# GpSimd waits, at every eighth indirect transfer, until all that it has begun have landed

## The chip, the cores and the metric

The kernel runs on one core of one Trainium2 chip. The metric is device time in microseconds (us), lower is better. Profiles are of one execution; times besides are medians of several.

## What is computed

One transformer layer on 2,048 tokens of 128 features, in float32: an attention block of an unusual kind, and then a mixture of experts. In the part that matters here, each token is normalised, a router gives it 8 of 64 experts with weights, every expert is a small gated network (128 to 88 to 128), and the weighted outputs are added to the token. Cut to that part:

```
x = x + attention(layernorm(x))            # 2048 x 128
h = layernorm(x)
scores = sigmoid(h @ gate_w.T)             # 64 experts, 8 groups, the best 4 groups stay
topk_idx = top_k(masked scores + bias, 8)
topk_w = 2.5 * scores[topk_idx] / sum(scores[topk_idx])
routed = sum over the 8 of  topk_w * ((silu(h @ Wg[e].T) * (h @ Wu[e].T)) @ Wd[e].T)
out = x + routed + shared_expert(h)
```

## The kernel before

The tokens are worked in four chunks of 512 (four tiles of 128 rows each). The attention stages of the chunks overlap, and the routing of a chunk follows its attention. What an expert has to do is sorted into slots: two arrays in device memory (`slots_d[0]`, `slots_d[1]`; `slot_rows` in the profile), one for each half of the tokens, of 16,384 rows of 128 floats each. Each expert owns whole pages of 128 slots in each half.

GpSimd (POOL in the profile) does the sorting by indirect DMAs, each of which moves 128 rows of 512 bytes (64 KB) to or from places that a column of `rows8` gives:

- The **scatter** (line 97): when VectorE has the slot numbers of a chunk ready (`rows_ready`, written at line 1220), POOL issues 32 indirect transfers (4 tiles, 8 experts per token) from `xn2` into the slots. Four chunks make 128 transfers. The semaphore `slots_filled[h]` counts those of a half; SyncE (SP) starts to load a half's slots when all 64 have landed.
- The **tile stage**: 64 groups of 512 slots (32 for each half) go through SP's load (line 378, into a ring of 8 in `kbd`), transposes, matmuls with the expert's weights (lines 585, 604, 615, 624), and SP's store back into the slots (line 382). A counter, `groups_stored`, follows the stores.
- The **gather** (line 420): 128 indirect transfers bring the expert outputs of a token back, 4 tiles for one rank of expert at a time. Before each four, POOL waits until the groups concerned are stored. The rows land in a ring of 32 (`back`, which is `vbd` in the profile; its semaphores `back_in` count four transfers each), and from the 33rd on each gather waits until VectorE has used the row 32 places back (`added`).
- The **adds** (line 518): VectorE multiplies each gathered tile with its weights and adds it to `x`, in the order of the gathers, four at a time as `back_in` allows. In the tile stage they stand between its other work at a fixed rate, 7 for 3 groups. When the last adds are done, SP stores the output tiles (line 403).

All of it is written out by hand: each engine has its own program, in a fixed order, and engines meet by semaphores. Nothing on POOL comes between the transfers but such waits. POOL's program behind its early set-up is: scatter of chunks 0 to 3, then the gathers.

Of the kernel before, what the change touches and what calls it, by code (L numbers as in the profile page):

```python
# [21 lines left out]
S = CHUNK // P  # L22
# [67 lines left out]
    return not (isinstance(n, int) and n == 0)  # L90


def scatter(g, m, slots_d, rows8, xn2, slots_filled):
    for i in range(m * S, (m + 1) * S):
        for k in range(8):
            at_k = bass.IndirectOffsetOnAxis(ap=rows8[:, i * 8 + k:i * 8 + k + 1], axis=0)
            g.indirect_dma_start(out=slots_d[m // 2][:, :], out_offset=at_k, in_=xn2[:, i, :], in_offset=None)\  # L97
                .then_inc(slots_filled[m // 2], 16)
# [41 lines left out]
def attention(nc, x_rows, wqkv_d, bqkv_d, wout_d, bout_d, qw_d, phase_d, gates_d, logit_d,  # L140
              gw_d, gbias_d, v_d, k_d, q_d, y_d, wpack_d, slots_d, out_rows, wall, w_loaded, x, xn2, rw,
              pos, pos8, rows8, tile_col, groups_due, slots_filled, ident, bank):
    with ExitStack() as ctx:
# [3 lines left out]
        def sem(name):  # L147
            return ctx.enter_context(nc.semaphore(name))
# [183 lines left out]
        RING, X_RING, BACK, BATCH = 4, 8, 32, 4  # L332
# [14 lines left out]
        back_in = [sem(f"back_in{n}") for n in range(BACK // BATCH)]  # L347
# [10 lines left out]
        def backward(m):  # L358
            q, k, i = m // PAIRS, 7 - m % PAIRS // S, m % S
            return q, q * S + i, k  # L360
# [45 lines left out]
        def tiles_gpsimd(pool):  # L406
            pool.wait_ge(due_ready, 1)
            pool.wait_ge(r_ps, 2 * NCHUNK)
            for m in range(NCHUNK * PAIRS):
                q, n, k = backward(m)  # L410
                if m % PAIRS == 0:
                    _, awaited = nc.values_load_multi_w_load_instructions(
                        groups_due[0:1, q, :], engines=(mybir.EngineType.Pool,), min_val=1, max_val=LAST)
                if m % S == 0:
                    pool.wait_ge(groups_stored, awaited[k])
                    pool.nop(nofuse=True)
                if m >= BACK:
                    pool.wait_ge(added, m - BACK + 1)
                at_k = bass.IndirectOffsetOnAxis(ap=rows8[:, n * 8 + k:n * 8 + k + 1], axis=0)
                nc.gpsimd.indirect_dma_start(out=back[:, m % BACK, :], out_offset=None, in_=slots_d[q // 2][:, :],  # L420
                                             in_offset=at_k).then_inc(back_in[m % BACK // BATCH], 16)
# [411 lines left out]
        def _(pool):  # L833
            c = Chain(pool, pool_s)
            g = nc.gpsimd
# [50 lines left out]
            for n in range(0, TILES, TILES // 2):  # L886
                k = c.step(g.memset(pos[:, n:n + TILES // 2, :], 0.0))
# [23 lines left out]
            def slots_out(m):  # L911

                if m % 2 == 0:
                    pool.wait_ge(slots_blank[m // 2], 16 * BLANKS)
                pool.wait_ge(rows_ready, m + 1)
                scatter(g, m, slots_d, rows8, xn2, slots_filled)

            def bias(f):

# [18 lines left out]
            for m in range(NCHUNK):  # L938
                slots_out(m)
            tiles_gpsimd(pool)  # L940

        @block.vector
# [996 lines left out]
```

## Time and profile before

| | |
|---|---|
| median of 3 runs | 539.47 us (537.39 to 541.38) |
| the profiled execution | 541.51 us |
| its span, first to last instruction | 539.8 us |
| mean granted TensorE clock | 0.853 |
| busy: PE (matmuls) | 427.1 us (79%) |
| busy: DVE (VectorE) | 375.3 us (70%) |
| busy: POOL (GpSimd) | 287.8 us (53%), of it 125.4 for the scatter, 125.5 for the gather |
| busy: ACT (ScalarE) | 261.1 us (48%) |

Busy time of POOL for an indirect transfer is the time in which it makes the transfer's descriptors; the data move afterwards, on the DMA engines, and are not part of it. The transfers of POOL are on the queue named q0, those of SP on q1.

### The profile page before, as it was taken

The page shows a single profiled execution, that of the slowest core. Times are in us where ns is not written, and L with a number is a line of the kernel's source. Part 1 is how long each engine was busy: PE and PEld are TensorE (multiplying, and loading weights), DVE is VectorE, ACT ScalarE, POOL GpSimd, SP SyncE. Part 2 cuts the span into 40 slices and gives each one's busy share as a digit, 9 for nine tenths or more (in the row PEclk, how much of TensorE's full clock was granted, in tenths as well). Part 3 has the DMA queues.
Part 4 walks back from the last instruction along what each step waited for, and adds up shares of the span by engine and source line. Part 5 has one row for each costly group of instructions (what it writes and reads, how often), then busy time and mean ns, then how long its engine had stood idle before and what let it go on. Part 6 is the DMA issues. An engine that isn't in the chain of part 4 may idle for free.

```text
span 539.8 us, 11722 instructions
## 1 busy us (share of the span) xinstructions
PE 427.1 (79%) x3686; PEld 349.8 (65%) x3687; DVE 375.3 (70%) x1269; ACT 261.1 (48%) x466; POOL 287.8 (53%) x344
## 2 busy tenths in 40 slices
PE   2585699799987986858316779999999999999930
PEld 1232664684675455747115769999999999997520
DVE  6887536686789697976952965787776666666842
ACT  6564447458645753024105447666666666664200
POOL 8240202024000057777777777777767754777874
PEclk9789579959975797656757889999999999999985
DMA  7397938959780129257996346767777776755132
GB/s 182 50 357 211 276 82 281 150 133 325 204 93 1 40 74 241 72 105 172 322 259 237 113 148 210 234 221 233 235 215 230 229 223 193 232 166 165 48 108 58
DMA packets 108002, 96.25 MB, mean 178 GB/s; under 512 B 34482, under 2 KB 82866, under 8 KB 107954
## 3 DMA queue, kind: packets, MB, share of 16 engines
q1 hardware_dynamic: 95154, 62.09, 43.4%
q0 software_dynamic: 12800, 33.57, 18.9%
q8 instruction: 23, 0.38, 0.3%
q14 instruction: 25, 0.20, 0.1%
HBM read 44.25 MB, written 51.38 MB: 177 GB/s over the span
## 4 chain that ended last, share of the span: by engine, by line
PE 50%; DVE 21%; DMA 9%; SPq 8%; ACT 6%; issue 4%; POOL 1%; POOLq 0%; DVEq 0%
PE bank L604 14%; PE bank L624 10%; PE bank L585 5%; PE bank L615 5%; PE bank L1680 4%; SPq L718 4%; DMA kbd<-k_strips 3%; DVE wall L1034 2%; DMA vbd<-slot_rows,rows 2%; PE bank L1664 2%; DMA q_strips<-wall 1%; SPq L752 1%; POOL vbd L420 1%; PE bank L1665 1%; SPq L711 1%
## 5 line engine op out<-in xcount | busy, mean ns | idle before, releaser
L97 POOL DMA_INDIRECT slot_rows<-xn,rows x128 | 125.4, 979 | 98.3 <-DVE rows L1220 59.8
L420 POOL DMA_INDIRECT vbd<-slot_rows,rows x128 | 125.5, 981 | 51.9 <-issue 32.6
L604 PE MATMUL bank<-wall,amp 128*128 x512 | 89.9, 320 | 8.4 <-DVE sh_hid L489 4.4
L604 PEld LDWEIGHTS bank<-wall,amp 128*128 128x128 f32 x512 | 78.5, 194 | 9.7 <-issue 9.6
L624 PE MATMUL bank<-wall,amp 88*128 x512 | 68.3, 277 | 0.5 <-DVE qs L496 0.5
L893 POOL DMA_DIRECT2D slot_rows<-pos x32 | 17.3, 546 | 93.5 <-ACT wall L1481 62.4
L624 PEld LDWEIGHTS bank<-wall,amp 88*128 88x128 f32 x512 | 63.0, 193 | 1.3 <-issue 1.2
L496 DVE COPY qs<-bank 128x512 f32<-128x512 f32 x56 | 38.7, 692 | 34.9 <-PE bank L624 34.9
L430 ACT ACTIVATE amp<-bank 128x512 f32<-128x512 f32 x64 | 38.2, 597 | 48.8 <-PE bank L585 48.8
L489 DVE TENSOR_TENSOR sh_hid<-ex,bank 128x176 f32<-128x176 f32 x128 | 41.6, 335 | 23.9 <-ACT ex L438 23.2
L1680 PE MATMUL bank<-qs,kbd 128*32 128x16 f32 x1024 | 46.5, 247 | 9.5 <-DMA kbd<-k_strips 7.6
L438 ACT ACTIVATE ex<-bank 128x176 f32<-128x176 f32 x128 | 40.5, 318 | 27.9 <-PE bank L604 27.3
L1680 PEld LDWEIGHTS bank<-qs,kbd 128*32 128x32 f32 x1024 | 46.1, 204 | 12.2 <-DMA kbd<-k_strips 8.5
L518 DVE SCALAR_TENSOR_TENSOR x<-vbd,wk,x 128x128 f32<-128x128 f32 x128 | 37.7, 346 | 15.4 <-DMA vbd<-slot_rows,rows 15.3
L585 PE MATMUL bank<-ident,kbd 128*128 128x128 f32 x256 | 39.7, 278 | 8.7 <-DMA kbd<-slot_rows 8.7
L1034 DVE TENSOR_TENSOR wall<-bank,wall 128x512 f32<-128x512 f32 x48 | 31.2, 685 | 17.4 <-ACT wall L1491 6.5
L444 ACT ACTIVATE amp<-bank 88x512 f32<-88x512 f32 x64 | 38.0, 593 | 8.9 <-PE bank L615 1.6
L615 PE MATMUL bank<-ident,sh_hid 128*88 128x128 f32 x256 | 39.1, 276 | 0.0
L585 PEld LDWEIGHTS bank<-ident,kbd 128*128 128x128 f32 x256 | 30.7, 144 | 9.3 <-DMA kbd<-slot_rows 9.0
L615 PEld LDWEIGHTS bank<-ident,sh_hid 128*88 128x88 f32 x256 | 30.1, 124 | 1.9
L504 DVE SCALAR_TENSOR_TENSOR mix<-pos,rw 128x64 f32<-128x64 f32 x128 | 29.0, 280 | 0.3
L1491 ACT ACTIVATE wall<-wall,ones,gain 128x512 f32<-128x512 f32 x32 | 23.4, 802 | 6.3 <-DVE wall L1021 6.3
(266 smaller groups left out, 696.0 us busy)
## 6 DMA issues: line engine op xcount, KB each, us to landing
slot_rows<-pos POOLq DMA_DIRECT2D x32, 512.0 KB, 5.5
kbd<-slot_rows SPq DMA_DIRECT2D x64, 256.0 KB
slot_rows<-qs SPq DMA_DIRECT2D x64, 256.0 KB
wall<-in_wpack SPq DMA_DIRECT2D x22, 256.0 KB
q_strips<-wall SPq DMA_DIRECT2D x16, 256.0 KB, 3.0
qs<-q_strips SPq DMA_DIRECT2D x16, 256.0 KB, 5.6
k_strips<-wall SPq DMA_DIRECT2D x8, 256.0 KB, 3.5
kbd<-k_strips SPq DMA_DIRECT2D x16, 128.0 KB, 6.8
```

The source lines that it names most:

```text
L97: g.indirect_dma_start(out=slots_d[m // 2][:, :], out_offset=at_k, in_=xn2[:, i, :], in_offset=None)\
L420: nc.gpsimd.indirect_dma_start(out=back[:, m % BACK, :], out_offset=None, in_=slots_d[q // 2][:, :], in_offset=at_k).then_inc(back_in[m % ...
L430: a_.activation(slot_xT[:, s % 2, :], bank[xT_bank(s)][:, :], ACT.Copy).then_inc(slot_xT_ready, 1)
L438: a_.activation(gate[:, s % 2, 2 * b:2 * b + 2, :], src[:, :, 0:NI], ACT.Silu).then_inc(gate_ready, 1)
L489: v.tensor_tensor(hid[:, s % 2, 2 * b:2 * b + 2, :], gate[:, s % 2, 2 * b:2 * b + 2, :], src[:, :, NI:2 * NI], ALU.mult).then_inc(hid_read ...
L496: v.tensor_copy(slot_y[:, s % RING, :, :].rearrange("p t e -> p (t e)"), bank[7][:, :])\
L585: ins = t.transpose(bank[bk][:, n * P:(n + 1) * P], slot_x[:, r8, n, :], ident[:, :])
L604: ins = t.matmul(bank[bk + n // 2][:, n % 2 * 2 * NI:(n % 2 + 1) * 2 * NI], slot_xT[:, r4 % 2, n * P:(n + 1) * P], up_cols[:, :, bass.ds(a ...
L615: ins = t.transpose(bank[6][0:NI, n * P:(n + 1) * P], hid[:, r4 % 2, n, :], ident[:, :])
L624: ins = t.matmul(bank[7][:, n * E:(n + 1) * E], hidT[0:NI, r4 % 2, n * P:(n + 1) * P], wall[0:NI, bass.ds(at[n], E)], start=True, stop=True)
L1034: v.tensor_tensor(dst[:, :], bank[b + (a if k else 0)][:, :], gain_t[w, "xy"[a]][:, :], ALU.mult)\
L1680: ins = t.matmul(bank[6][32 * n4:32 * n4 + 32, n1 * 16:n1 * 16 + 16], kbd[:, :, :, n].rearrange("p s h -> p s h"), qs[:, :, :, n], start=T ...
```

## The change

Before a transfer that is a multiple of eight, POOL waits for all transfers that it has begun. In the scatter the count starts anew with each half, so the waits stand before transfers 8, 16, ..., 56 of the 64 of a half, on the half's own semaphore. In the gather they stand before transfers 8, 16, ..., 120 of the 128, on the two semaphores of the eight transfers before. No instruction is added, removed or moved besides the waits, and no other engine's program changes.

```
+REST = 8
+
+
+def scatter(pool, g, m, slots_d, rows8, xn2, slots_filled):
     for i in range(m * S, (m + 1) * S):
         for k in range(8):
+            begun = (i - m // 2 * 2 * S) * 8 + k
+            if begun and begun % REST == 0:
+                pool.wait_ge(slots_filled[m // 2], 16 * begun)
             at_k = bass.IndirectOffsetOnAxis(ap=rows8[:, i * 8 + k:i * 8 + k + 1], axis=0)
             g.indirect_dma_start(out=slots_d[m // 2][:, :], out_offset=at_k, in_=xn2[:, i, :], in_offset=None)\
                 .then_inc(slots_filled[m // 2], 16)
...
                 if m % S == 0:
                     pool.wait_ge(groups_stored, awaited[k])
                     pool.nop(nofuse=True)
+                if m and m % REST == 0:
+                    for old in range(m - REST, m, BATCH):
+                        pool.wait_ge(back_in[old % BACK // BATCH], 16 * BATCH * (old // BACK + 1))
                 if m >= BACK:
                     pool.wait_ge(added, m - BACK + 1)
...
-                scatter(g, m, slots_d, rows8, xn2, slots_filled)
+                scatter(pool, g, m, slots_d, rows8, xn2, slots_filled)
```

POOL's program, the whole scatter, before (the brackets are the semaphores that an instruction waits for, a count at the end of a row is of instructions in a row without waits):

```order
L97 DMA slot_rows<-xn,rows 16384x128 [waits rows_ready,slots_blank0]
L97 DMA slot_rows<-xn,rows 16384x128 x31
L97 DMA slot_rows<-xn,rows 16384x128 [waits rows_ready]
L97 DMA slot_rows<-xn,rows 16384x128 x31
L97 DMA slot_rows<-xn,rows 16384x128 [waits rows_ready,slots_blank1]
```

POOL's program, the same place, now (the line number is that of the changed file):

```order
L103 DMA slot_rows<-xn,rows 16384x128 [waits rows_ready,slots_blank0]
L103 DMA slot_rows<-xn,rows 16384x128 x7
L103 DMA slot_rows<-xn,rows 16384x128 [waits slots_filled0]
...
L103 DMA slot_rows<-xn,rows 16384x128 [waits slots_filled0,rows_ready]
...
L103 DMA slot_rows<-xn,rows 16384x128 [waits rows_ready,slots_blank1]
```

Runs of 31 transfers without a wait have become runs of 7; a half has seven waits more, and the first transfer of the second half has none.

POOL's program, the second quarter of the gather, before:

```order
L412 TENSOR_LOAD groups_due
L412 ISA x16
L420 DMA vbd<-slot_rows,rows 128x128 [waits groups_stored,added]
L420 DMA vbd<-slot_rows,rows 128x128 [waits added] x3
L420 DMA vbd<-slot_rows,rows 128x128 [waits groups_stored,added]
```

And now:

```order
L418 TENSOR_LOAD groups_due
L418 ISA x16
L429 DMA vbd<-slot_rows,rows 128x128 [waits groups_stored,added,back_in7,back_in6]
L429 DMA vbd<-slot_rows,rows 128x128 [waits added] x3
L429 DMA vbd<-slot_rows,rows 128x128 [waits groups_stored,added]
```

Every other transfer that waits for `groups_stored` now waits for two `back_in` semaphores as well; the order of the transfers is as it was.

## Rows read from the trace of the kernel before

**Rows 1.** The page's groups of instructions: POOL's transfers (busy, mean ns | idle before, releaser).

```profile
L97 POOL DMA_INDIRECT slot_rows<-xn,rows x128 | 125.4, 979 | 98.3 <-DVE rows L1220 59.8
L420 POOL DMA_INDIRECT vbd<-slot_rows,rows x128 | 125.5, 981 | 51.9 <-issue 32.6
```

**Rows 2.** Stretches: length; PE, PEld, DVE, ACT, POOL busy; clock, DMA share, GB/s.

```profile
234.00:280.60 46.60, 23.80 (x210) 18.33 (x210) 32.40 (x124) 10.89 (x17) 35.74 (x36) 0.61 0.82 216
280.60:357.20 76.60, 61.77 (x448) 58.99 (x449) 48.49 (x238) 40.38 (x85) 58.20 (x60) 0.90 0.60 199
357.20:440.00 82.80, 82.80 (x673) 82.05 (x671) 59.77 (x264) 50.91 (x113) 61.06 (x64) 1.00 0.73 226
...
509.00:539.80 30.80, 8.84 (x44) 5.43 (x42) 11.26 (x32) 1.78 (x3) 19.27 (x21) 0.70 0.28 79
```

**Rows 3.** POOL's timeline: scatter 1, 64, 97 and 128, and gather 1 (start, us, idle before).

```profile
192.86 1.08 POOL L97 DMA_INDIRECT slot_rows<-xn,rows  x1 [59.54 <-DVE rows L1220]
...
274.38 0.97 POOL L97 DMA_INDIRECT slot_rows<-xn,rows  x1 [0.30 <-issue]
...
316.51 0.97 POOL L97 DMA_INDIRECT slot_rows<-xn,rows  x1 [0.30 <-issue]
...
355.96 0.97 POOL L97 DMA_INDIRECT slot_rows<-xn,rows  x1 [0.30 <-issue]
357.23 0.99 POOL L420 DMA_INDIRECT vbd<-slot_rows,rows  x1 [0.30 <-issue]
```

**Rows 4.** POOL's timeline: gathers 33, 65 and 69, those with the longest waits.

```profile
400.12 0.95 POOL L420 DMA_INDIRECT vbd<-slot_rows,rows  x1 [2.80 <-DVE x L518]
...
447.23 0.95 POOL L420 DMA_INDIRECT vbd<-slot_rows,rows  x1 [6.82 <-DVE x L518]
...
456.13 0.95 POOL L420 DMA_INDIRECT vbd<-slot_rows,rows  x1 [4.18 <-DVE x L518]
```

**Rows 5.** The chain that ended last, its last stretch: start, us, what.

```profile
508.85 0.41 PE bank L638
...
528.40 2.46 DMA vbd<-slot_rows,rows
...
533.41 2.51 DMA vbd<-slot_rows,rows
```

**Rows 6.** VectorE's timeline: the first two adds.

```profile
399.50 0.61 DVE L518 SCALAR_TENSOR_TENSOR x<-vbd,wk,x 128x128 f32<-128x128 f32 x2
```

**Rows 7.** DMA queues, 192.8 to 258: POOL's queue (packets, MB, share); transfers begun.

```profile
q0 software_dynamic: 1517, 3.12, 17.0%
...
slot_rows<-xn,rows POOLq DMA_INDIRECT x51
```

**Rows 8.** The same, 192.8 to 356.

```profile
q0 software_dynamic: 4032, 8.27, 15.6%
...
slot_rows<-xn,rows POOLq DMA_INDIRECT x128
```

**Rows 9.** The same, 400 to 430.

```profile
q0 software_dynamic: 704, 1.44, 19.6%
...
vbd<-slot_rows,rows POOLq DMA_INDIRECT x24
```

**Rows 10.** The chain that ended last, where the tile stage begins.

```profile
279.83 0.71 SPq L718
...
280.64 4.96 DMA kbd<-slot_rows
```

**Rows 11.** Timeline near 499: POOL's longest transfer and VectorE's adds.

```profile
498.85 2.97 DVE L518 SCALAR_TENSOR_TENSOR x<-vbd,wk,x 128x128 f32<-128x128 f32 x11
...
499.20 3.46 POOL L420 DMA_INDIRECT vbd<-slot_rows,rows  x1 [0.31 <-DVE x L518]
```

**Rows 12.** The same near 526.

```profile
525.90 0.95 POOL L420 DMA_INDIRECT vbd<-slot_rows,rows  x1 [0.30 <-issue]
...
526.00 1.14 DVE L518 SCALAR_TENSOR_TENSOR x<-vbd,wk,x 128x128 f32<-128x128 f32 x4 [3.02 <-DMA vbd<-slot_rows,rows]
```

More of the change, by code:

```diff
@@ L90, in has_before @@
     return not (isinstance(n, int) and n == 0)
-def scatter(g, m, slots_d, rows8, xn2, slots_filled):
+REST = 8
+def scatter(pool, g, m, slots_d, rows8, xn2, slots_filled):
     for i in range(m * S, (m + 1) * S):
         for k in range(8):
+            begun = (i - m // 2 * 2 * S) * 8 + k
+            if begun and begun % REST == 0:
+                pool.wait_ge(slots_filled[m // 2], 16 * begun)
             at_k = bass.IndirectOffsetOnAxis(ap=rows8[:, i * 8 + k:i * 8 + k + 1], axis=0)
```

## The prediction

> **What bounds the kernel now.** I read the groups of the page first, then the stretches, POOL's timeline, and the end of the chain of waits. The page's shares mislead: POOL is busy for 53% of the span, and over the whole chain TensorE has the largest part. But POOL's work lies in one piece. From the first scatter at 192.86 to the last gather at 533.41 it issues 256 transfers [rows 3, 5], and the reader is to see in its timeline that nearly every one starts 0.30 us after the end of the one before. A transfer takes 0.98 us of POOL [rows 1] and the next starts 1.28 us after it in the scatter ((355.96 - 192.86) / 127 [rows 3]) and 1.25 us in the gather ((533.41 - 528.40) / 4 [rows 5]). The gather begins one pitch after the last scatter [rows 3]. In 340 us POOL has real waits at three places only, 2.80, 6.82 and 4.18 us [rows 4]; the group's 51.9 us of idle time agree, less 128 pauses of 0.30 (38.4), which leaves 13.5 [rows 1].
>
> The tile stage runs beside it and is TensorE's: busy for all 82.80 us of the stretch from 357 to 440 at full clock [rows 2]. It ends near 509 [rows 5]. From there the chain is POOL's gathers, their landing, four adds, and again POOL. So the end is set by POOL's rate, and there are 30 us in which nothing else of size is left to do [rows 2]. A microsecond added to POOL between 192.86 and 533.41 moves the end by one, unless one of the three waits takes it up.
>
> **What the change adds.** No instruction is added but waits, so only their length costs. There are 7 in each half of the scatter and 15 in the gather, 29 in all. Without a rest, the next transfer starts one pitch after the last one's start; with it, when the last one has landed and POOL has started anew. So a rest costs the landing time, counted from the start of the transfer, plus the restart, less the pitch.
>
> *Restart.* The gather at 400.12 waited for the first add, one of two that begin at 399.50 and take 0.61 together, so that the first ends about 0.31 to 0.35 after its start; from there to 400.12 it is 0.27 to 0.31 [rows 4, 6]. I take 0.27.
>
> *Landing in a quiet stretch.* 2.46 to 2.51 us from the start of a gather to the release of the add, with DMA engines 28% busy [rows 5, 2]. The rest costs 2.5 + 0.27 - 1.25 = 1.5 us.
>
> *Landing in a busy stretch.* No row shows it directly, since nobody waits for a single scatter. The queue's packets tell it: 8.27 MB in 4,032 packets is 2.05 KB each, so a transfer of 64 KB is 32 packets. At 356 us, 128 transfers had begun and 4,032 / 32 = 126 had moved; two under way at a pitch of 1.28 is a landing of about 2.6 us [rows 8]. At 430, 24 begun and 22 moved: again two, 2.5 us, with the DMA engines 73% busy [rows 9, 2]. At 258, in the stretch in which SP loads the expert weights and the engines are 82% busy, 51 begun and 47.4 moved: 3.6 under way, 4.6 us [rows 7, 2]. So a rest costs about 1.55 us in most places, and 4.6 + 0.27 - 1.28 = 3.6 us beside the weights. These counts leave out the semaphore's way to the waiter and are low rather than high.
>
> The Trainium skill has a formula for such a transfer (DMA: Bandwidth & Descriptors, Anatomy of one DMA): about 2.0 us fixed plus the bytes over 436 GB/s, an estimate of 2.15 us for 64 KB. The quiet rows say 2.5. By the formula a rest would cost 1.15 us everywhere, 29 would cost 33, and the sum would come out at 562.
>
> *Where the dense ones fall.* The first half's scatters end at 274.38 before [rows 3]; with rests they reach to about 292. Its last three rests stand between 245 and 290, beside the weights, and the second half's first near 303, behind a burst of eight tile loads. I count four at 3.6, and 25 at 1.55: 14.4 + 38.8 = 53.2 us.
>
> *What takes up some of it.* The three waits in the gather go, since POOL comes later than what it waits for: 2.80 + 6.82 + 4.18, less the 0.30 that stays at each, is 12.9 us. That holds only if what releases them is not itself as late. Two of them, before the four of a rank, stand for tile groups that were not yet stored. The tile stage does become later: SP loads the first group at 280.64, right behind its last weights [rows 10], and needs the whole first half landed. With four quiet rests (6.2) and three dense ones (10.8) before it, the last scatter of that half starts 17 us later, at 291, and lands about 294. So the tile stage starts 13 us later, and the groups behind the waits at 447 and 456 come at 460 and 469. POOL comes to gather 65 at 357.2 + 30 (the scatter's 14 rests) + 64 x 1.25 + 8 x 1.55, which is 480: no wait. In the same way the fourth chunk's slot numbers, which VectorE makes in the tile stage's first steps, come at 328 instead of 315, and POOL reaches them at 316.51 + 17 + 7 = 340 [rows 3]: no wait either. The tile stage itself would end at 522, far ahead of POOL; what VectorE's in-order adds may hold it up is covered by the same margin.
>
> *Queued behind the rests* is POOL's own rest of the program alone. VectorE's adds wait for it, and the output stores for these; the tail behind the last gather (533.41 to 539.8) stays as it is.
>
> The sum: 53.2 - 12.9 = 40.3 us. On the profiled execution's 541.51 that gives 581.8. The median of the runs is 2.0 lower, but the counted landings are low, so I leave it there: **582 us**, about 8% slower.
>
> **The rivals.**
>
> *Rests that pay for themselves (not slower).* If a transfer cost POOL less when nothing is in flight, the rests could give their price back. To break even, 40.3 us over 256 transfers, each would have to take 0.16 us less than 0.98; at 0.20 less the kernel would be at about 531. The profile speaks against it: the first transfer, behind 59 us of idle time, took 1.08 us, and the gather behind 6.82 us of idle, when all before it had long landed, took 0.95, as much as those with two others under way [rows 3, 4, 12].
>
> *The tile stage alone decides.* If the gather had room for its rests and for the scatter's delay, only the 13 us by which the tile stage starts later would be left: 541.5 + 13.4 = 555. For it: three waits show some room. Against it: 12.9 us of room against 53, and the tail in which POOL sets the pace.
>
> *Rests that do not wait.* If the count were always reached when POOL asks, the time would stay at 540. The shortest landing in any row is 2.46 us, twice the pitch, so it would need the semaphores to count otherwise than the code says.
>
> *Dearer rests.* If the rests of the gather cost what those beside the weights cost, 29 x 3.6 - 12.9 is 91 us: 633. A narrower form lies in who works when a rest ends: the landing that frees POOL also frees VectorE's four adds. At 499.20 one transfer took 3.46 us instead of 0.95 while VectorE ran eleven adds on end [rows 11]. If every gather behind a rest paid these 2.5 us, 15 of them would add 38: 620. Against it, at 525.90 a transfer took 0.95 while four adds ran from 526.00 to 527.14 [rows 12], and four is what a rest frees. The Trainium skill has the mechanism as a rule (SBUF — State Buffer, SBUF: two separate sides, the box on VectorE blocking DMA): GpSimd cannot write descriptors while VectorE holds the port pair that they share. The row at 499.20 agrees with it, the one at 525.90 does not, so by the rule it would be 620 and by the nearer row nothing.
>
> **How the numbers follow.** Forecast 0.86; dearer rests 0.05; the tile stage alone 0.04; rests that do not wait 0.02; rests that pay 0.03. The range comes from the forecast's own bounds. Below: all rests at 1.2 us, as if the landing were a little over 2.2, is 35 - 12.9 = 22, about 564. Above: the gather's 15 rests midway between quiet and dense, 2.6 instead of 1.55, is 16 more, and two more dense ones are 4: 602. I take 565 to 604, and leave the rivals outside. The three runs lie within 0.7% of each other, so 1% is about what can be told from no change. Faster by over 1% is the rests that pay, 0.03; within 1% those that do not wait and a little of the rest, 0.03; slower 0.94.
>
> **What would show it.** In the changed profile POOL's timeline should have a gap before every eighth transfer, of some 1.8 us (the price and the usual 0.30) in most places and about 4 around 250 to 290, and none of the waits at gathers 33, 65 and 69. The gather should begin near 387, the tile stage's first load near 294, TensorE's last matmul near 522, and the last gather near 574. POOL's 0.95 to 0.98 us for a transfer should be unchanged. I am wrong if the gaps are shorter than the quiet landing, if the gather finds its groups not stored, or if transfers behind a rest get shorter or longer.

## The result and the profile after

The changed kernel takes 595.56 us (median of 10 runs, 593.46 to 599.04) against 539.41: a ratio of 1.104, interval 1.1005 to 1.1075. It is 56 us slower; the forecast was 582, some 42 slower, with a range to 604. The profiled execution took 598.21 us, its span is 596.4. Two executions among the experiments below, one of the kernel before (547.21 us) and one with waits that always hold (547.31), took over 1.5% longer than the fastest of the same kernel and are left out of the medians and ratios.

POOL's transfers on the page of the changed kernel, and VectorE's adds (busy, mean ns | idle before, releaser):

```profile
L103 POOL DMA_INDIRECT slot_rows<-xn,rows x128 | 125.4, 980 | 131.8 <-DVE rows L1229 60.0
L429 POOL DMA_INDIRECT vbd<-slot_rows,rows x128 | 123.3, 964 | 77.1 <-issue 61.5
L527 DVE SCALAR_TENSOR_TENSOR x<-vbd,wk,x 128x128 f32<-128x128 f32 x128 | 38.6, 345 | 71.1 <-DMA vbd<-slot_rows,rows 71.0
```

A transfer costs POOL what it did [rows 1]; only idle time has grown. The gather's is 77.1 us, of which 128 pauses of 0.30 are 38.4, so 38.7 are waits, where there were 13.5. The scatter's waits have a row of their own among POOL's waits (us in total, times, longest):

```profile
POOL slot_rows L103 <- DMA slot_rows<-xn,rows: 37.2, 14, 5.9
POOL vbd L429 <- issue: 61.5, 107, 3.4
POOL vbd L429 <- DMA vbd<-slot_rows,rows: 8.8, 3, 3.5
```

That is 37.2 less 14 x 0.30, 33.0 us. Of the 15 rests in the gather the profile names the releaser for three and puts the others under "issue", which has grown from 32.6; the length of the idle time is right either way. The sum: 33.0 + 38.7, less the 13.5 that went and the 2.5 by which the one long transfer of before [rows 11] was longer than the rest (none is now), is 55.7. The first scatter starts 0.6 later than before, and the last gather at 590.11 instead of 533.41, which is 56.7, so the way between them has grown by 56.1.

POOL's timeline of the changed kernel, some rests and the rows ahead of them (start, us, idle before and its releaser):

```profile
193.48 1.07 POOL L103 DMA_INDIRECT slot_rows<-xn,rows  x1 [60.03 <-DVE rows L1229]
...
215.79 0.97 POOL L103 DMA_INDIRECT slot_rows<-xn,rows  x1 [0.30 <-issue]
218.29 0.97 POOL L103 DMA_INDIRECT slot_rows<-xn,rows  x1 [1.54 <-DMA slot_rows<-xn,rows]
...
252.17 0.97 POOL L103 DMA_INDIRECT slot_rows<-xn,rows  x1 [0.30 <-issue]
259.07 1.14 POOL L103 DMA_INDIRECT slot_rows<-xn,rows  x1 [5.93 <-DMA slot_rows<-xn,rows]
...
390.94 0.99 POOL L429 DMA_INDIRECT vbd<-slot_rows,rows  x1 [0.30 <-issue]
...
467.95 0.95 POOL L429 DMA_INDIRECT vbd<-slot_rows,rows  x1 [3.02 <-issue]
470.00 0.95 POOL L429 DMA_INDIRECT vbd<-slot_rows,rows  x1 [1.10 <-issue]
...
567.76 0.95 POOL L429 DMA_INDIRECT vbd<-slot_rows,rows  x1 [2.27 <-issue]
570.37 0.95 POOL L429 DMA_INDIRECT vbd<-slot_rows,rows  x1 [1.66 <-DVE x L527]
...
578.00 0.95 POOL L429 DMA_INDIRECT vbd<-slot_rows,rows  x1 [0.30 <-issue]
581.21 1.06 POOL L429 DMA_INDIRECT vbd<-slot_rows,rows  x1 [2.25 <-issue]
```

A rest's price is the step from the last start to the next, less the pitch. In a quiet stretch of the scatter the step is 2.50 us (price 1.23), beside the weights 6.90 (5.6), in the quiet end of the gather 3.21 (1.95). Taken from all 29 steps so, the rests cost 20.6 in the first half, 12.5 in the second and 36.0 in the gather: 69.1 us. The rest of the 71.7 (33.0 + 38.7) is mostly two odd pauses in the gather, 1.10 us before the row at 470.00 and 1.66 before that at 570.37, each one transfer behind a rest; together they are 2.1 us longer than the usual 0.30. What makes them is not shown.

The end of the chain of waits in the changed kernel, and from the source view of the gather's line the time from a gather's start to its landing:

```profile
585.08 2.50 DMA vbd<-slot_rows,rows
...
590.11 2.50 DMA vbd<-slot_rows,rows
```

```profile
DMA to landing us min/median/max: 2.4/2.8/4.0
```

The quiet landing is 2.50 as before [rows 5]; over the whole gather the median is 2.8. So of the step of 3.21 at 581, 2.50 is landing and 0.71 is restart, not 0.27.

SP's timeline, the first loads of the tile stage; the end of TensorE's timeline; and, from source views before and after, the last matmuls of the tile groups (lines 624 and 633) and of the shared expert (647 and 656):

```profile
297.67 4.52 SPq L384 DMA_DIRECT2D kbd<-slot_rows  x9
```

```profile
539.60 2.08 PE L656 MATMUL bank<-sh_w,sh_hid 88*128 88x128 f32 x8 [7.48 <-DVE sh_hid L536]
...
568.39 2.08 PE L656 MATMUL bank<-sh_w,sh_hid 88*128 88x128 f32 x8 [3.69 <-DVE sh_hid L536]
```

```profile
L624 PE MATMUL bank<-wall,amp x512: 273/275/418, 299.4 to 496.8; 88*128 x171
L647 PE MATMUL bank<-sh_w,sh_hid x64: 272/275/377, 499.0 to 518.1; 88*128 88x128 f32 x64
```

```profile
L633 PE MATMUL bank<-wall,amp x512: 273/275/510, 314.6 to 520.8; 88*128 x171
L656 PE MATMUL bank<-sh_w,sh_hid x64: 273/294/582, 526.6 to 570.0; 88*128 88x128 f32 x64
```

The tile stage begins 17 us later than before [rows 10], and the shared expert's matmuls, behind it, are stretched to 570, since VectorE makes their input between adds that now wait for gathers.

### The profile page after: what moved, and what is told of

It reads as the page before. It is cut to its first block and busy times, and to the rows that moved or that the text cites. A ratio compares the mean times of both kernels' runs of the same rounds, so it can differ in the third digit from the quotient of the medians.

```text
span 596.4 us, 11739 instructions
## 1 busy us (share of the span) xinstructions
PE 443.8 (74%) x3686; PEld 358.0 (60%) x3687; DVE 373.2 (63%) x1269; ACT 263.2 (44%) x466; POOL 286.8 (48%) x344
## 5 line engine op out<-in xcount | busy, mean ns | idle before, releaser
L429 POOL DMA_INDIRECT vbd<-slot_rows,rows x128 | 123.3, 964 | 77.1 <-issue 61.5
L633 PE MATMUL bank<-wall,amp 88*128 x512 | 69.7, 280 | 0.3
L902 POOL DMA_DIRECT2D slot_rows<-pos x32 | 18.3, 580 | 92.5 <-ACT wall L1490 62.0
L505 DVE COPY qs<-bank 128x512 f32<-128x512 f32 x56 | 38.7, 690 | 29.7 <-PE bank L633 29.7
L1689 PE MATMUL bank<-qs,kbd 128*32 128x16 f32 x1024 | 47.8, 249 | 7.2 <-DMA kbd<-k_strips 5.0
L656 PEld LDWEIGHTS bank<-sh_w,sh_hid 88*128 88x128 f32 x64 | 10.9, 253 | 28.5 <-DVE sh_hid L536 27.8
```

The lines of the kernel that those rows point to most:

```text
L505: v.tensor_copy(slot_y[:, s % RING, :, :].rearrange("p t e -> p (t e)"), bank[7][:, :])\
L633: ins = t.matmul(bank[7][:, n * E:(n + 1) * E], hidT[0:NI, r4 % 2, n * P:(n + 1) * P], wall[0:NI, bass.ds(at[n], E)], start=True, stop=True)
L1689: ins = t.matmul(bank[6][32 * n4:32 * n4 + 32, n1 * 16:n1 * 16 + 16], kbd[:, :, :, n].rearrange("p s h -> p s h"), qs[:, :, :, n], start=T ...
```

## The experiments

The theory: POOL's transfers are one chain from the first scatter to the end; a rest lengthens it by its price, and the gather's three old waits give back what they held, once. The rivals: the time follows from the tile stage's later start alone; the waits cost by being there; nothing is given back. The ratios below are not the quotients of the medians beside them; the two differ by up to three thousandths.

**The scatter's rests alone.** The gather's three added lines are taken out.

```
-                if m and m % REST == 0:
-                    for old in range(m - REST, m, BATCH):
-                        pool.wait_ge(back_in[...], ...)
```

> The scatter's 14 rests alone. In the changed kernel they cost 33.1 us. Theory (a rest moves the end one for one, less the waits that it takes up): the gather starts near 390, finds its groups stored, and the waits of 12.9 and the long transfer of 2.5 us go: 541 + 17.7, about 558. Rival, the tile stage alone sets the time: 541 + 13, about 554. Rival, nothing is taken up: 574.

Measured: 560.63 us against 540.17, ratio 1.041 (1.032 to 1.050). Its runs spread from 557 to 565, so that 558 and 554 are not well told apart by the time; the trace (of the fastest, 556.96) has 32.4 us of rests, and none of the old waits in the gather. Nothing taken up, 574, is out. POOL's first scatter and last gather in this kernel:

```profile
190.33 1.07 POOL L103 DMA_INDIRECT slot_rows<-xn,rows  x1 [58.59 <-DVE rows L1226]
...
548.93 0.95 POOL L426 DMA_INDIRECT vbd<-slot_rows,rows  x1 [0.30 <-issue]
```

The way from one to the other is 358.60 us, where it was 340.55 [rows 3, 5]: 18.05 longer, near the theory's 17.7.

**The gather's rests alone.**

```
-            if begun and begun % REST == 0:
+            if False and begun % REST == 0:
```

> The gather's 15 rests alone, which cost 36.0 us in the changed kernel. The tile stage stays where it was. Theory: the same waits are taken up once more, 36.0 - 15.4 = 20.6, about 561, so that this and the scatter alone add up to some 15 us less than the whole change. Rival, the two halves add up to the whole (nothing is taken up twice): 578.

Measured: 565.36 us, ratio 1.047 (1.040 to 1.055). POOL's first scatter and last gather:

```profile
194.21 1.07 POOL L103 DMA_INDIRECT slot_rows<-xn,rows  x1 [60.20 <-DVE rows L1229]
...
557.65 0.95 POOL L429 DMA_INDIRECT vbd<-slot_rows,rows  x1 [0.30 <-issue]
```

By the medians the two parts, 20.5 and 25.2, add up to 45.7, and the whole change costs 56.2, so the parts are 10.5 short; the first part's four runs make that loose. By the traces the way from the first scatter to the last gather grows by 18.05 and 22.89, together 40.9, and by 56.1 in the whole change: 15 short, the 15 that theory takes off twice, and not the 0 of the rival. The tile stage begins here at 281.13, as it did before the change, and the kernel is the slower of the two parts all the same, so the tile stage's later start is not what sets the time.

**The second half's scatter rests alone.**

```
-            if begun and begun % REST == 0:
+            if begun and begun % REST == 0 and m >= 2:
```

(The gather's rests are out in this kernel and the next.)

> The second half's 7 scatter rests alone, which cost 12.5 us in the changed kernel. Theory: the tile stage does not wait for them, so the gather's waits stay where they were in time, and they take up all of the 12.5: 540 to 542. Rival, a microsecond on GpSimd before the gather moves the end by one: 552.

Measured: 545.55 us, ratio 1.0087 (1.0054 to 1.0119), some 5 us more. In its trace the seven rests cost 16.9 us, not 12.5 (the first has a step of 5.55, beside the tile stage's first loads, which without the first half's rests fall at another time). The gather has no wait left of a microsecond or more. POOL's first scatter and last gather:

```profile
194.11 1.07 POOL L103 DMA_INDIRECT slot_rows<-xn,rows  x1 [60.29 <-DVE rows L1226]
...
538.74 0.95 POOL L426 DMA_INDIRECT vbd<-slot_rows,rows  x1 [0.30 <-issue]
```

The way between them is 344.63 us, 4.1 longer than before. So 12.8 of 16.9 are gone, which is what the old waits held: the theory's mechanism, and a miss of 4 us by the size of the rests.

**The first half's scatter rests alone.**

```
-            if begun and begun % REST == 0:
+            if begun and begun % REST == 0 and m < 2:
```

> The first half's 7 scatter rests alone, 20.6 us in the changed kernel. They delay the tile stage too, by some 13 to 15. Theory: the gather comes 20.6 later and the groups that it waits for 13 to 15 later, so that its waits shrink but do not all vanish, and the end moves by what the tile stage lost: 552 to 556. Rival, GpSimd's own delay less all of the 12.9: 549. Rival, nothing is taken up: 562.

Measured: 555.89 us against 541.12, ratio 1.026 (1.022 to 1.031), 14.8 more, as the theory has it. The waits of gathers 65 and 69 are still there; POOL's timeline of this kernel:

```profile
462.13 0.95 POOL L426 DMA_INDIRECT vbd<-slot_rows,rows  x1 [2.68 <-DVE x L524]
...
471.03 0.95 POOL L426 DMA_INDIRECT vbd<-slot_rows,rows  x1 [4.17 <-DVE x L524]
```

The profile names VectorE's adds as what ended these waits, but gather 65 asks for 33 adds and 39 have begun by then. Both gathers also wait for stored groups, which SP counts: here and before, they start 1.12 or 1.13 us after SP begins a store. So the waits are for the tile groups. Gather 69 starts 14.9 us later than before [rows 4], and that, with its wait, is what the end has lost. So a rest in the first half delays the releaser as well as the waiter, and the waits take up less of it; only with the other rests does POOL come so late that they vanish. In this kernel alone, the rival "the tile stage decides" is right.

**Waits that always hold.** The scatter as before the change; in the gather the rest names only the older four transfers.

```
                 if m and m % REST == 0:
-                    for old in range(m - REST, m, BATCH):
-                        pool.wait_ge(back_in[...], ...)
+                    old = m - REST
+                    pool.wait_ge(back_in[old % BACK // BATCH], 16 * BATCH * (old // BACK + 1))
```

> The scatter as before the change; in the gather a wait at every eighth transfer, but only for the older four of the eight, which began 5 us and more earlier and have landed. Theory (only waiting costs, the wait itself nothing): as the kernel before, 541. Rival, a wait in front of a transfer costs 0.4 to 0.5 us whether or not it holds: 15 of them less what the gather's waits take up, 541 too for those ahead of the wait at gather 69, and 3 to 4 more for the 7 behind it, 545.

Measured: 541.01 against 541.12, ratio 0.999 (0.996 to 1.002). A wait that holds costs nothing that can be seen: in the quiet end of this kernel's trace the transfer behind one, the first row, starts 0.31 us after the end of the transfer ahead of it; the next, without one, 0.30.

```profile
526.29 0.95 POOL L429 DMA_INDIRECT vbd<-slot_rows,rows  x1 [0.31 <-issue]
...
527.55 0.95 POOL L429 DMA_INDIRECT vbd<-slot_rows,rows  x1 [0.30 <-issue]
```

The cost of the change is waiting, and a rest that lets four transfers stay under way does not wait.

**One semaphore instead of two in the gather's rests.** The whole change, but

```
-                    for old in range(m - REST, m, BATCH):
-                        pool.wait_ge(back_in[...], ...)
+                    old = m - BATCH
+                    pool.wait_ge(back_in[old % BACK // BATCH], 16 * BATCH * (old // BACK + 1))
```

> The whole change, but each rest in the gather waits only for the semaphore of the last four transfers, not for those of the last four and the four before. Theory: a gather's restart is 0.4 us longer than a scatter's since the second semaphore needs a wait of its own ahead of the transfer; with one semaphore the 15 steps fall from 3.2 in the quiet stretch to 2.8 and the whole is 6 us below the changed kernel, about 589. Rival, the 0.4 us lie in the landing or in VectorE's adds, which begin at the same moment: no difference, 595.

Measured: 586.04 us against 540.17, ratio 1.085 (1.078 to 1.091). That is 45.9 above its kernel before, where the change is 56.2. POOL's timeline of it, the last rest:

```profile
569.52 0.95 POOL L429 DMA_INDIRECT vbd<-slot_rows,rows  x1 [0.30 <-issue]
572.27 1.01 POOL L429 DMA_INDIRECT vbd<-slot_rows,rows  x1 [1.80 <-DMA vbd<-slot_rows,rows]
```

The step is 2.75 instead of 3.21, so 0.46 less, and the gather's rests cost 27.5 us instead of 36.0. The two odd pauses are gone as well, 2.1 us. VectorE's adds begin at the same landing in both, so they are not the cause.

**The same two semaphores in the other order.**

```
-                    for old in range(m - REST, m, BATCH):
+                    for old in range(m - BATCH, m - REST - 1, -BATCH):
```

> The whole change with the two waits of a gather's rest in the other order, the newest four first. The run with one semaphore was 8 to 9 us faster than the changed kernel. If that came from which wait sits on the transfer itself (the one that is released last now does), this is as fast, about 587, with quiet steps of 2.7. If it came from there being two waits instead of one, it stays at 595, with quiet steps of 3.2.

Measured: 586.90 us against 541.12, ratio 1.084 (1.079 to 1.089). The last rest in POOL's timeline of it:

```profile
569.71 0.95 POOL L429 DMA_INDIRECT vbd<-slot_rows,rows  x1 [0.31 <-issue]
572.46 1.01 POOL L429 DMA_INDIRECT vbd<-slot_rows,rows  x1 [1.80 <-DMA vbd<-slot_rows,rows]
```

Two waits as in the change, and the step of the run with one. So the 0.46 us hang on the order in which the waits are written, not on their number. The traces show why. The transfer's own instruction carries the wait that is written first, for the older four in the changed kernel and for the newest four in this one; the others are carried by an instruction of their own ahead of it, on line 427 from gather 33 on. The one ahead of the last rest, in the changed kernel and then in this one (x1: there is one; its length in ns as min, median and max, and its start in us):

```profile
L427 POOLq EVENT_SEMAPHORE  x1: 7512/7512/7512, 573.0 to 573.0; - x1
```

```profile
L427 POOLq EVENT_SEMAPHORE  x1: 2440/2440/2440, 564.7 to 564.7; - x1
```

In the changed kernel it ends at 573.00 + 7.51 = 580.51, with the landing (578.00 + 2.50), and the transfer starts 0.70 us behind it, at 581.21. That distance is 0.70 or 0.71 us at each of the gather's 15 rests. Here it ends at 567.1, 5 us before the transfer; the landing releases the transfer itself, and 0.25 us are left for the restart (2.75 less a landing of 2.50). So a transfer whose turn comes only when a separate wait is released starts later than one that stands ready. What POOL does in the 0.45 us between is not shown. The two odd pauses are not in this kernel either; they stand in all three kernels whose rests name the older four first and wait for the newest too (the change, the gather's rests alone, the rest at every sixteenth), and a shorter one, 0.72 us, in the waits that always hold.

**A rest at every sixteenth.** `REST = 16`, with 13 rests, and four semaphores in those of the gather.

> The change with a rest at every sixteenth transfer: 3 in each half, 7 in the gather, whose rests name four semaphores instead of two. By the prices in the changed kernel these are about 8 + 4 + 17 = 29 us, less 15 that are taken up: 554. Rival, each semaphore more in a rest costs half a microsecond again: 7 more, 561.

Measured: 562.56 us, ratio 1.039 (1.034 to 1.044). The time is that of the rival, but its cause is not. The last rest in POOL's timeline of this kernel:

```profile
535.91 0.95 POOL L429 DMA_INDIRECT vbd<-slot_rows,rows  x1 [2.43 <-DVE x L527]
...
538.52 0.95 POOL L429 DMA_INDIRECT vbd<-slot_rows,rows  x1 [1.66 <-issue]
```

The step of the rest, the first row, is 2.43 + 0.95 = 3.38, that is 0.17 above the two semaphores' 3.21, not a microsecond; the second row is one of the two odd pauses, which are here too. Taken from the steps, the rests cost 11.1 + 4.5 + 18.3 = 33.9 where I had reckoned 29, the first half's beside the weights most of all, and the odd pauses 2.1. From the first scatter to the last gather POOL needs 20.6 us more than before, so that 15.4 were taken up, as reckoned; and in this execution POOL's first scatter came 2.1 us late. Not quite half the rests, 13 of 29, cost about half of the 69.1.

## Why the prediction was right, and where it was off

**The chain.** Right: a rest on POOL moves the end, and the old waits give back their 13 us. The sum of the changed trace closes to about a microsecond, the waits that always hold cost nothing (541.01), and the two parts alone add up, in the traces, to 15 less than the whole.

**The price of a rest.** This is the term that was mis-sized: 53.2 us forecast, 69.1 measured. In the scatter 29.9 stood against 33: the quiet rests were dearer in the sum than in fact (1.55 against 1.23), those beside the weights cheaper (3.6 against up to 5.6), and eight of the 14 steps are 3 us or longer where four were counted. These errors partly cancel, which is luck. The count of packets under way [rows 7] gave 4.6 us of landing at 258, but the changed trace's step there is 6.90. The larger part is the gather: 15 x 1.55 = 23.3 stood against 36.0. Two reasons, both shown, of some 6.4 us each. The restart was taken from a gather that waited for VectorE's add [rows 4, 6], 0.27 us; behind a rest it is 0.70, and with the waits' order turned it falls to 0.25. And the landing in the busy stretch was taken as 2.5 from the packets [rows 9], which I said leave out the semaphore's way; the steps less 0.70 leave landings of 2.7 to 3.7 us at the first eight rests, beside the tile stage, 2.5 to 2.7 at the other seven, and 3.0 in the mean. The time came to lie in the range because its upper end had the gather's rests at 2.6 us, for slower landings alone; they cost 2.4, and half of the excess was the restart, which that bound did not name.

**What is taken up.** The three waits went as forecast, 12.9 us. But 15.2 were taken up in all (69.1 of rests and 2.1 of odd pauses, less the 56.1 by which POOL's way grew): the long transfer of before went too, 2.5 us that the sum left out. The same working gives 15.2 to 15.5 us for the other four kernels whose gather waits for the newest transfers. That the releasers come in time was right for the whole change, by a wide margin: gather 65 starts at 494.95, and in the run of the first half's rests its groups were stored by 462. That run also shows the condition failing: there the later tile stage keeps 6 us of the waits.

**Times in the changed profile.** The gather began at 390.94 (387 forecast), the first load was at 297.67 (294), the last gather at 590.11 (574). TensorE's last matmul was at 570, not 522. The 522 began from a misreading: 509 [rows 5] is where the chain leaves TensorE, while before the change the last matmul of the tile groups is at 496.8 and the last of all at 518.1. The tile groups now end at 520.8, still early, but the shared expert's matmuls wait for VectorE, whose adds wait for the gathers. It stands beside POOL's chain and costs nothing.

**The rivals.** Rests that pay for themselves: no, a transfer took 0.95 us behind a rest as before. Rests that do not wait: no, every eighth step is longer. The tile stage alone: not for the change; its mechanism decides when only the first half rests. Dearer rests: the gather's cost 2.4 us in the mean, not the 3.6 of the first form; of the second form, a long transfer beside VectorE's four adds, little showed: the one at 581.21 took 1.06 us beside them, 0.11 more than usual. What made the gather's rests dearer was their restart and, beside the tile stage, their landing. The Trainium skill's fixed part and rate (DMA: Bandwidth & Descriptors, Anatomy of one DMA) would have given 562, further off: the estimate of 2.15 us is under the shortest landing of a gather in the changed trace, 2.4. For a quiet scatter it is near: the step of 2.50 less the restart of 0.27 leaves 2.2, an estimate, since no trace shows a scatter's landing by itself.

## What to carry to other kernels

An engine that issues transfers at a fixed pitch pays, at each wait for its own transfers, their landing and the restart less that pitch; in the changed kernel 1.2 to 5.6 us, and nothing in the gather when the wait leaves four transfers under way. Time lost ahead of an existing wait comes back at that wait, once, unless the loss also delays what releases it. Where one instruction follows several waits, try the order in which they are written: the one that is released last, written first, was worth 0.44 to 0.54 us at each of the gather's last seven rests.

## What was not expected of the hardware

The order of two waits ahead of one POOL transfer changes its restart by 0.46 us (steps of 3.21 and 2.75).

One transfer of 3.46 us, beside eleven adds on end, is in the kernel before [rows 11] and again in two experiments in which the gather keeps ahead of VectorE (the first half's rests alone, waits that always hold), and at 3.16 in a third (the second half's rests alone); the changed kernel, whose adds never bunch so, has none. Two more kernels have eleven adds on end, and there the bunch does not hold every transfer. The scatter's rests alone:

```profile
511.79 2.96 DVE L524 SCALAR_TENSOR_TENSOR x<-vbd,wk,x 128x128 f32<-128x128 f32 x11
...
512.77 0.97 POOL L426 DMA_INDIRECT vbd<-slot_rows,rows  x1 [0.30 <-DVE x L524]
...
514.05 1.55 POOL L426 DMA_INDIRECT vbd<-slot_rows,rows  x1 [0.30 <-DVE x L524]
```

A transfer wholly inside the bunch took 0.97 us there, and 0.96 with a rest at every sixteenth. What all six have in common is that the lengthened transfer ends 0.82 to 0.85 us after the bunch does. That points at the adds, but no run takes them away, and why one transfer passes and another is held is open.
